# Softmax denominators of a cross-attention: adding the exponentials of three key chunks by accumulating transfers before one product

## What was changed

The exponentials get four slots of one chunk each instead of three; batch b's chunk c lies in slot (3b + c) mod 4. GpSimd's queue adds the second chunk's exponentials (125 x 1792 float32, 896 KB) onto the first's and then the third's onto that sum, by two transfers that accumulate into SBUF, the second issued when the first has landed. One denominator product over the sum remains for each batch but the last; it stands after the fourth score tile of the next batch and waits for both transfers. Inverting and weighing move into the next batch too. The last batch keeps three products, at its end. Buffers of the feed-forward part (`sq_sb`, `ssq`) move into the room of the exponentials and contexts, and `den_t` into `q_full`.

```diff
+E_SLOTS = 4
+def slot(b, c):
+    return (NC * b + c) % E_SLOTS
...
+            def add_exponentials(b, c):
+                pool.wait_ge(exp_done, 12 * b + 4 * c + 4)
+                if c == 1:
+                    pool.wait_ge(pv_done, 3 * b + 1)
+                if b > 0 or c > 1:
+                    pool.wait_ge(e_added, 16 * (2 * b + c - 1))
+                pool.dma_start(e_v[:, slot(b, 0), :, :], e_v[:, slot(b, c), :, :], accum_op=ALU.add).then_inc(e_added, 16)
...
-                weigh(b)
+                if b > 0:
+                    weigh(b - 1)
+                if b + 1 < B:
+                    add_exponentials(b, 1)
+                    add_exponentials(b, 2)
                 if b in (1, 2, 3):
                     load_gate_up(b)
...
+            weigh(B - 1)
...
             def exp(b, u):
                 c, g = u // G, u % G
                 act.wait_ge(sc_done, 12 * b + u + 1)
-                if g == 0 and b > 0:
-                    act.wait_ge(pvc_done, 3 * b + c - 2)
+                if g == 0 and c == 1 and b > 0:
+                    act.wait_ge(den_done, b)
...
             def invert(b):
-                dve.wait_ge(pvc_done, 3 * (b + 1))
+                dve.wait_ge(den_done, b + 1)
...
+                        if i == 5 and b > 0:
+                            invert(b - 1)
...
-            def weight_sums(b, c):
-                if c == 0 and b > 0:
+            def weight_sums(b):
+                if b > 0:
                     pe.wait_ge(den_turned, b)
...
+                chunks = 1 if b + 1 < B else NC
+                if b + 1 < B:
+                    pe.wait_ge(e_added, 32 * (b + 1))
+                for c in range(chunks):
...
+                last.then_inc(den_done, 1)
...
+                    if u == 3 and b > 0:
+                        weight_sums(b - 1)
                     if u == 6:
                         weighted_values(b, 0)
-                    if u == 9:
-                        weight_sums(b, 0)
...
                 weighted_values(b, 1)
-                weight_sums(b, 1)
...
                 weighted_values(b, 2)
-                weight_sums(b, 2)
+                if b + 1 == B:
+                    weight_sums(b)
```

More of the change, by code:

```diff
@@ L115, in layer @@
         mask_less = sb("mask_less", [G * B, NKEY + 1], BF16)
-        ec_flat = sb("ec_sb", [P, NC * G * RS + 2 * KD * NKEY], F32)
+        ec_flat = sb("ec_sb", [P, E_SLOTS * G * RS + 2 * KD * NKEY], F32)
         kq_flat = sb("kq_st", [P, 2 * 2 * G * NKEY + 2 * 2 * HS], BF16)
@@ L137, in layer @@
         w_sign = sb("w_sign", [P, NCH], BF16)
-        sq_sb = sb("sq_sb", [P, 2, N], F32)
-        ssq = sb("ssq", [P, TOK], F32)
         rms = sb("rms", [P, 2, 4], F32)
-        e_sb = ec_flat[:, 0:NC * G * RS]
-        ctx_flat = ec_flat[:, NC * G * RS:NC * G * RS + 2 * KD * NKEY]
+        e_sb = ec_flat[:, 0:E_SLOTS * G * RS]
+        ctx_flat = ec_flat[:, E_SLOTS * G * RS:E_SLOTS * G * RS + 2 * KD * NKEY]
         k_flat = kq_flat[:, 0:2 * 2 * G * NKEY]
@@ L155, in layer @@
         rec = q_rest[:, 0:RS]
-        den_t = ssq[:, 0:RS]
-        e_v = e_sb[0:KC, :].rearrange("p (c g n) -> p c g n", c=NC, g=G)
+        den_t = q_full[:, 0:RS]
+        e_v = e_sb[0:KC, :].rearrange("p (c g n) -> p c g n", c=E_SLOTS, g=G)
         x2n = ctx_flat[:, 0:2 * D].rearrange("p (s n) -> p s n", s=2)
@@ L169, in layer @@
         hidden = [h.rearrange("p (j n) -> p j n", j=KH) for h in hidden_flat]
+        sq_sb = ec_flat[:, KH * PART_TOK[1]:KH * PART_TOK[1] + 2 * N].rearrange("p (s n) -> p s n", s=2)
+        ssq = ec_flat[:, KH * PART_TOK[1] + 2 * N:KH * PART_TOK[1] + 2 * N + TOK]
         split_h = [h.bitcast(F16).rearrange("p (j a n) -> p j a n", j=KH, a=2) for h in hidden_flat]
@@ L184, in layer @@
         x_in = [sem(f"x_in{t}") for t in range(NT)]
+        e_added = sem("e_added")
         id_in, wq_in, wo_in, wk_in, wv_in, gm_in, rows_in, mask_in = (
@@ L203, in layer @@
             sem(n) for n in ("mx_done", "mx_read", "max_h", "max_split", "mt_done", "max_copied"))
-        sc_done, exp_done, pvc_done, pv_copied, den_turned, den_inv, rec_done, o_done = (
-            sem(n) for n in ("sc_done", "exp_done", "pvc_done", "pv_copied", "den_turned", "den_inv", "rec_done", "o_done"))
+        sc_done, exp_done, pv_done, den_done, pv_copied, den_turned, den_inv, rec_done, o_done = (
+            sem(n) for n in ("sc_done", "exp_done", "pv_done", "den_done", "pv_copied", "den_turned", "den_inv",
+                             "rec_done", "o_done"))
         abs_done, mean_done, mean_copied, scale_done, mask_done, sign_done, signed, hat_done, rest_done, w_done = (
@@ L409, in exp @@
                 act.wait_ge(sc_done, 12 * b + u + 1)
-                if g == 0 and b > 0:
-                    act.wait_ge(pvc_done, 3 * b + c - 2)
-                act.activation(e_v[:, c, g, :], bank[SC[u % 2]][0:KC, 0:RS], ACT.Exp).then_inc(exp_done, 1)
+                if g == 0 and c == 1 and b > 0:
+                    act.wait_ge(den_done, b)
+                act.activation(e_v[:, slot(b, c), g, :], bank[SC[u % 2]][0:KC, 0:RS], ACT.Exp).then_inc(exp_done, 1)
             def double_abs(n):
@@ L428, in copy_sums @@
             def copy_sums(b):
-                act.wait_ge(pvc_done, 3 * (b + 1))
+                act.wait_ge(pv_done, 3 * (b + 1))
                 act.activation(o_t[:, :, b * S:(b + 1) * S], bank[PV][:, 0:RS].rearrange("p (r n) -> p r n", r=R),
@@ L696, in _ @@
                     x2_low(0)
+                    invert(B - 2)
                     quantize(9, 0)
@@ L703, in _ @@
                     x2_low(2)
-                invert(b)
+                    invert(B - 1)
             def hidden_units(part, j):
@@ L899, in weighted_values @@
                     to = slice(g * DH, (g + 1) * DH)
-                    pe.matmul(bank[PV][to, 0:RS], v_sb[0:KC, b % 2, c, to], e_v[:, c, g, :], start=(c == 0), stop=(c == NC - 1))
-            def weight_sums(b, c):
-                if c == 0 and b > 0:
-                    pe.wait_ge(den_turned, b)
[L905 to L908, removed]
+                    last = pe.matmul(bank[PV][to, 0:RS], v_sb[0:KC, b % 2, c, to], e_v[:, slot(b, c), g, :],
+                                     start=(c == 0), stop=(c == NC - 1))
+                last.then_inc(pv_done, 1)
+            def weight_sums(b):
+                if b > 0:
+                    pe.wait_ge(den_turned, b)
+                chunks = 1 if b + 1 < B else NC
+                if b + 1 < B:
+                    pe.wait_ge(e_added, 32 * (b + 1))
+                for c in range(chunks):
+                    for g in range(G):
+                        to = slice(g * DH, (g + 1) * DH)
+                        last = pe.matmul(bank[DEN][to, 0:RS], ones[0:KC, 0:DH], e_v[:, slot(b, c), g, :], start=(c == 0),
+                                         stop=(c == chunks - 1))
+                last.then_inc(den_done, 1)
             def group_means(n, halves=range(NM)):
```

## The computation

```python
scores = jnp.einsum('bqghd,bkgd->bghqk', Q, K) + m * rel
scores = jnp.where(mask[:, None, None, None, :], scores, neg)
w = jax.nn.softmax(scores, axis=-1)
out = jnp.einsum('bghqk,bkgd->bqghd', w, V)
return out.reshape(b, q_len, G * Hpg * dh) @ Wo
```

## Baseline

| | before |
|---|---|
| median of 3 runs | 385.93 us |
| the profiled execution | 387.24 us, span 385.3 us |
| TensorE matmul busy | 368.4 us (96%) |
| VectorE busy | 297.1 us (77%) |
| ScalarE busy | 173.1 us (45%) |
| GpSimd busy | 29.1 us (8%) |
| denominator products (line 907) | 192 matmuls, 22.6 us busy |
| share of TensorE (matmul) in the chain that ended last | 63% |

### One profiled run, no edit

The page is one execution under the profiler, slowest core; times in us unless marked ns, Lnnn a source line. Parts: engine busy times, 40 slices in busy tenths (PEclk is TensorE's granted clock), DMA queues, the critical chain, the costliest instruction groups (busy, mean ns, idle before and its releaser), DMA issues.

```text
span 385.3 us, 5485 instructions
## 1 busy us (share of the span) xinstructions
PE 368.4 (96%) x1962; PEld 185.4 (48%) x1962; DVE 297.1 (77%) x597; ACT 173.1 (45%) x312; POOL 29.1 (8%) x38
## 2 busy tenths in 40 slices
PE   6898999999999999998899999999999999899996
PEld 2656444646364646463244555556544444444342
DVE  1785778678797988857787889999968999999511
ACT  1313144565456546534366354467455554444100
POOL 4310000101010101010031000000000000100000
PEclk8999999999999999999999999999999999999999
DMA  8843980716767774040058000000000000000101
GB/s 242 296 141 78 188 213 25 165 49 167 166 173 152 180 152 112 23 113 2 1 74 145 2 1 0 2 1 0 3 0 2 0 0 2 2 27 29 54 29 54
DMA packets 27111, 29.52 MB, mean 77 GB/s; under 512 B 2566, under 2 KB 22182, under 8 KB 27084
## 3 DMA queue, kind: packets, MB, share of 16 engines
q1 hardware_dynamic: 22240, 22.58, 20.9%
q0 software_dynamic: 4176, 6.29, 9.6%
q10 hardware_dynamic: 668, 0.29, 0.3%
HBM read 23.42 MB, written 1.84 MB: 66 GB/s over the span
## 4 chain that ended last, share of the span: by engine, by line
PE 63%; issue 16%; DVE 13%; DMA 3%; ACT 2%; SPq 1%; POOL 0%; POOLq 0%; DVEq 0%
PE bank L1032 12%; PE bank L848 6%; PE bank L1075 6%; PE bank L926 5%; PE bank L864 5%; PE bank L885 5%; PE bank L900 5%; PE bank L907 5%; PE bank L826 4%; PE bank L813 4%; PE bank L887 4%; DVE wqo L743 3%; DVE ec_sb L749 2%; DMA x_sb<-x 2%; PE bank L915 2%
## 5 line engine op out<-in xcount | busy, mean ns | idle before, releaser
L1032 PE MATMUL bank<-q_part,w_sb 128*128 128x384 f16 (+1 forms) x512 | 99.8, 353 | 0.8 <-DVE w_sb L617 0.8
L558 DVE TENSOR_REDUCE row_max<-bank 128x1 f32<-128x375 f32 x112 | 57.7, 543 | 30.9 <-PE bank L864 30.1
L1032 PEld LDWEIGHTS bank<-q_part,w_sb 128*128 128x128 bf16 x512 | 50.0, 98 | 49.0 <-issue 1.3
L412 ACT ACTIVATE ec_sb<-bank 125x448 f32<-125x448 f32 x96 | 51.0, 545 | 36.7 <-PE bank L887 36.6
L425 ACT ACTIVATE w_scale<-bank 128x512 bf16<-128x512 f32 x48 | 26.3, 593 | 31.5 <-PE bank L915 31.5
L885 PE MATMUL bank<-kq_st 98*125 98x448 bf16 x96 | 35.1, 366 | 2.0 <-ACT ec_sb L412 1.1
L864 PE MATMUL bank<-kq_st 106*128 106x375 bf16 (+1 forms) x128 | 33.6, 329 | 1.9 <-DVE row_max L558 1.1
L887 PE MATMUL bank<-kq_st 106*125 106x448 bf16 x96 | 33.9, 353 | 0.0
L1075 PE MATMUL bank<-w_sb,ec_sb 128*128 128x512 bf16 x128 | 28.1, 379 | 0.6 <-DVE ec_sb L749 0.6
L471 ACT ACTIVATE q_part<-bank 128x384 f32<-128x384 f32 (+1 forms) x32 | 17.3, 542 | 24.4 <-PE bank L1032 24.3
L418 ACT ACTIVATE w2abs<-w_sb 128x1024 bf16<-128x1024 bf16 x24 | 25.2, 1048 | 4.4 <-DVE w_hat L603 4.4
(11 more groups left out here) (90 smaller groups left out, 478.5 us busy)
## 6 DMA issues: line engine op xcount, KB each, us to landing
ec_sb<-ctx_t SPq DMA_DIRECT2D x8, 750.0 KB, 4.8
kq_st<-q_part SPq DMA_DIRECT2D x48, 112.0 KB, 3.4
kq_st<-k_part SPq DMA_DIRECT2D x48, 93.8 KB, 3.3
w_sb<-w_gu POOLq DMA_DIRECT2D x4, 1024.0 KB, 10.3
w_sb<-w_proj POOLq DMA_DIRECT2D x1, 2048.0 KB, 15.7
x_sb<-x SPq DMA_DIRECT2D x7, 256.0 KB, 8.8
out<-wqo SPq DMA_DIRECT2D x7, 256.0 KB, 2.0
wqo<-wq SPq DMA_DIRECT2D x1, 1024.0 KB, 10.9
```

Of the source, the lines that this page charges most:

```text
L412: act.activation(e_v[:, c, g, :], bank[SC[u % 2]][0:KC, 0:RS], ACT.Exp).then_inc(exp_done, 1)
L558: dve.tensor_reduce(row_max[:, i:i + 1], bank[MX[i % 3]][:, 0:NKEY], AX_X, ALU.max).then_inc(mx_read, 1)
L1032: last = pe.matmul(bank[to][:, 0:width], w_gu_v[:, j // JM, c, col:col + P], x2t[:, half, c, first:first + width], start=(c == 0 and half ...
```

## Measured

The kernel now needs 24.6% more time.

| | before | after |
|---|---|---|
| median | 385.8 us (4 runs) | 485.44 us (4 runs, 478.74 to 489.02) |
| ratio to before | | 1.2463, 95% interval 1.2348 to 1.2578 |
| the profiled execution | 387.24 us, span 385.3 us | 489.02 us, span 487.2 us |

The ratio is taken from the faster two of the four runs (478.74 and 483.49 us); the other two, the profiled one among them, lie over 1.5% above the fastest. By it the change costs 24.6%, some 95 us. The range that was given, 375 to 420 us, doesn't hold the time. From the page of the changed kernel: the busy time of the engines, the granted clock of TensorE in 40 slices (tenths), the chain that ended last by engine, and the transfers (KB, median us from issue to landing), which answer to the earlier trace rows.

A forecast was written before the change was run, and what follows sets the result against it. The prediction took two accumulating transfers in a row plus 5.4 us to bound each attention batch; six batches at about +2.2 us, less the gain in the long one, gave 398 us, 80% range 375 to 420.

The forecast's parts named there:

- The gain: 12 us, "all of it on the path": Attention part: taking two of three denominator products from TensorE in seven batches saves about 1.7 us each, 12 in all.
- busy for 18.65 of 18.74 us: TensorE in the attention batch from 129.64 to 148.38 us, at full clock; read as TensorE setting the pace.
- The length of a transfer: 7 to 9 us, scaled from converting loads: 896 KB accumulation on GpSimd's queue, estimated from GpSimd's converting loads: 10.3 us per 1 MB, 15.7 per 2 MB when quiet.
- A batch can't be shorter than 5.4 us plus two transfers: Attention batch: about 5.4 us from the waiting denominator product to the next first transfer, then two transfers one after the other.
- 19.4 to 23.4: Forecast batch period in us with the two transfers, against 18.7 before and 17 for TensorE alone.
- ScalarE's record at 138.10 us: Taken as the last of two exponentials up to the second chunk's end, ending 139.18; first transfer could start about 139.9.
- +2.2 us a batch: Forecast lengthening of each of six attention batches, less the gain in the long one, giving 398 us.
- the early batches at the upper end: Weight-loading batches, transfer engines already busy 0.74 against 0.13 in a later one, were put near the period's upper end.
- The load on the transfer engines: Attention part: transfer engines already busy 0.74 of weight-loading batches; used only to place early batches' periods at the upper end.

## Afterwards

### Why the prediction was wrong

The prediction named the right direction and was far too low: 398 us were forecast and 485.4 measured. The main cause of the measured outcome is the accumulating transfers: they make the small copies late that TensorE needs for the next batch (the row of score maxima, 7 KB, and the strips in which its keys and queries are stacked, some 100 KB each), and the denominator product waits for two of them in a row. Without them and without the wait for them, with all else as changed (the one product then sums the third chunk alone), the kernel takes 426.4 us, so 14.5 of the 24.6 points lost are theirs, some 56 of 95 us. In ratios to the kernel before:

| part of the change | how it was measured | points |
|---|---|---|
| the transfers and their wait | changed kernel, 1.2463, less the one without transfers, 1.1017 | +14.5 |
| four weight loads in another place | 1.1017 less 1.0391, with the loads put back | +6.3 |
| all else that moved, the remaining product and the inversion first | 1.0391 less 0.9887, two products left out and nothing moved | +5.0 |
| two of three products taken away | 0.9887 less 1 | -1.1 |

Each part was measured with the ones below it in place; in another order the shares could differ.

**The gain: 12 us, "all of it on the path".** This step failed. With two products of seven batches left out of the kernel before and nothing moved, 384.0 us were measured beside 387.6: under a third of the forecast. That TensorE was busy for 18.65 of 18.74 us showed no wait, and so it didn't show how near the next ones were. The copies that stack the next batch's queries and VectorE's maxima had come just in time (waits of 0.7 and 1.8 us in the whole run). With some 1.7 us less work per batch in front of them, TensorE waits 2.3 and 5.3 us for them; it is busy 9.1 us less and idle 5.0 us more.

**The length of a transfer: 7 to 9 us, scaled from converting loads.** A term that was mis-sized: 11.5 us were measured (10.9 to 12.6). A copy of the same bytes with nothing added takes 6.6 us, so 4.9 us come with the addition; both kinds were issued from GpSimd, so the difference is not that of the queue. The Trainium skill (DMA: Bandwidth & Descriptors, SWDGE vs HWDGE vs iDMA) says that an accumulating transfer has to be issued from GpSimd; no run here tried another engine.

**A batch can't be shorter than 5.4 us plus two transfers.** The 5.4 us are the way from the denominator product to the next first transfer. The mechanism is real. With the copies of stacked keys and queries left out, so that far less stands against the accumulations, the batches still took 29.4 to 31.3 us and the kernel 471.3 us, and TensorE waited at the denominator product in all seven batches. The constant was too small: from the second accumulation's landing to the next batch's first are 7.7 to 9.1 us there in the first five batches. With 11.5 us in place of 7 to 9, and that in place of 5.4, the floor is 30.7 to 32.1 us, where 19.4 to 23.4 were forecast; the changed kernel's batches took 31.7 to 36.6. Two things were left out of the 5.4 us. The way runs at a lower clock behind TensorE's wait (granted 0.55 from 144.4 to 153.5 us of that run). And `weigh`, which waits for the inversion, stands ahead of the transfer in GpSimd's line: in four of seven batches of the changed kernel the first transfer follows right behind it, with no wait for exponentials. The 5.4 also rest on a row that was misread: ScalarE's record at 138.10 us in the trace before holds two exponentials, and the second chunk's last is the first of them, which makes 4.9. And the sum took +2.2 us a batch where the middle of its own range gives +2.7, although it had put the early batches at the upper end.

**The load on the transfer engines was taken as a matter of size only.** This is the step that was missed. The prediction let the busy engines lengthen the accumulations and didn't ask whom the accumulations delay. One accumulation per batch into a buffer that nobody reads, with no wait of TensorE on it, took the kernel from 426.4 to 473.7 us. TensorE then waited 43.1 us for rows of maxima of 7 KB each, against 8.1 without the transfer, and 12.4 us for stacked queries, against 10.0. In the changed kernel these two waits were 57.1 us, and the denominator product's own wait 16.0, as the time was mostly gone before TensorE reached it. The rows of maxima came within 0.5 us of the first accumulation's landing in all seven batches. The queries came late because the strips of keys ahead of them held SyncE's line for 6.2 to 7.5 us, where they had taken 1.8 to 1.9. Plain copies, which land in 6.6 us, gave 471.6 us with 51.5 us of waiting for stacked queries. The Trainium skill (DMA: Bandwidth & Descriptors, Issuing engines are not separate DMA queues) says that transfers issued from different engines end up on the same 16 and interleave; the trace agrees that GpSimd's transfer delays those that SyncE and ScalarE issue, with strips of 94 KB landing in 10.4 us where they took 3.3. That a small copy gets through in between isn't what the rows of maxima show, which came only when the accumulation had about landed.

Either way alone, late copies beside one unread accumulation or the chain of two without the stacking copies, gives 45 to 47 of the 56 us, and they overlap. Which of them ends last changes from batch to batch of the changed kernel: in one the product waits for the second accumulation (3.68 us), in another the row scores wait for queries (11.55 us) and the product not at all. How the 56 us split between them stays open.

**What moved along was not in the sum.** The diff leaves the weight loads' lines untouched, but `weigh` in front of them moved half a batch on, and the loads came to run against the stacking copies and the last row of maxima. Put back behind the batch's start, and with no transfers, they gave 6.3 points, some 24 us (the ratio fell from 1.1017 to 1.0391). What else moved costs another 19 us (402.9 against 384.0). A part of it is shown: with the inversion and the remaining product in the next batch, TensorE's waits for row maxima grew from 1.1 and 5.1 us, by matmul and by weight load, to 9.0 and 16.5. About 5 of the 19 us lie in the last batch, where the three products stand at the end. These pieces weren't tried apart from each other. The buffers that moved cost nothing that the traces show: the feed-forward part takes 176.9 us in the kernel before and 177.0 in the changed one.

**The clock was not in the sum either.** With no transfers and the loads put back, TensorE's matmuls were busy for 366.7 us at a mean granted clock of 0.979; with the same products the changed kernel's were busy for 390.0 us at 0.895, 23.3 us more. In a stretch of 10.5 us in which it was busy for 1.59, the granted clock was 0.50, the level of 1.2 GHz. So a wait is paid a second time in the work around it: the first of the two matmuls of a score tile takes 446 ns in the mean in the changed kernel, and took 366 before.

### What to carry to other kernels

A busy share near 100% says that an engine hasn't waited, not how much work can be taken off it before it does: look at how late the inputs behind that work come, and price the removal alone, in place. Before a large transfer is put into a loop, find the small copies that run beside it and who waits for them; a transfer that TensorE never waits for can cost nearly as much as one that it waits for (47 us here). When an operation moves on an engine that also issues transfers, follow every transfer behind it in its line to its new place.

### What the runs showed of the hardware

- A transfer from SBUF to SBUF of 125 rows of 7 KB on GpSimd's queue landed in 11.5 us when it added in float32, and in 6.6 us when it copied.
- Beside it, the issue of a strip of stacked keys on the other queue took 1.74 us in the median (up to 3.03), where it took 0.60 before, and 0.60 with the accumulations left out: large transfers also hold up the engine that issues the small ones.
- A copy of 7 KB, issued 3.9 us behind an accumulation of 875 KB, let its reader go on only after 7.75 us, about when the accumulation landed, although they were issued from different engines. Issued 0.9 us behind a load of 2 MB, it did so after 6.6 us, and after 2.2 us with no large transfer in front of it.
